# The dense expert layer of a two-layer vision tower: units of two blocks with half of the routing ahead, and loops written out

## The chip, the cores and the metric

One NeuronCore of a Trainium2 chip runs the whole program in one launch. The metric is device time in microseconds (us), the median of three executions; lower is better. Engines are named as in the profile: PE is TensorE (its weight loads are PEld), DVE is VectorE, ACT is ScalarE, POOL is GpSimd, SP is SyncE, whose queue issues transfers. Each has its own queue of instructions and works it off in order; semaphores tie the queues together.

## The reference

64 images of 128 x 128 become 64 tokens each (two levels of Haar wavelets, resized to 8 x 8, and a 7 x 64 matrix), 4096 tokens of 64 features in all. Two layers follow, each an attention and a top-2 layer of eight experts. The change lies mostly in the expert layer of the first:

```python
x = x + y @ wo.T                                # causal attention, 4 heads, ahead of it
flat = _rmsnorm(x, ln2_w).reshape(-1, Cx)       # v * rsqrt(mean(v * v) + 1e-6) * w
probs = jax.nn.softmax(flat @ router_w.T, axis=-1)
tp, ti = jax.lax.top_k(probs, TOPK)             # 2 of 8
tp = tp / (jnp.sum(tp, axis=-1, keepdims=True) + 1e-09)
weights = jnp.sum(tp[..., None] * jax.nn.one_hot(ti, NE, dtype=flat.dtype), axis=1)
out = jnp.zeros_like(flat)
for e in range(NE):                             # hidden 170 each
    hh = jax.nn.silu(flat @ w1[e].T) * (flat @ w3[e].T)
    out = out + weights[:, e:e + 1] * (hh @ w2[e].T)
return x + out.reshape(Bx, Tx, Cx)
```

The second layer has a differential attention (two softmaxes subtracted, 8 heads) with a gate, and experts of hidden 682.

## The kernel before

Tokens lie in 32 tiles of 128 (NT), or 8 groups of 512 (NG). The program is a chain of stages, one after the other, each with its own queue order on every engine: tokens and a norm, a linear attention, a norm, the causal attention, `dense()`, a norm, the differential attention, its gate, the routing of the second layer and its experts.

`dense()` (lines 1448 to 1803) computes all eight experts for every token and weighs each hidden unit by the token's weight for its expert, zero for six of the eight. The 8 x 170 hidden units are 11 blocks (BLOCKS0): eight of 128 rows, then 126, 126 and 84. A step s is one block of one group, 88 in all. For it TensorE runs `up` (L1506, L1507: two matmuls for the gate and two for the linear half, since features and weights are split into f16 high and low parts, into PSUM banks s%2 and 2+s%2) and a spread matmul (L1515), which copies the weights of the tokens, 16 rows (8 experts, high and low part), to the rows of the block, into bank 4+s%2. ScalarE takes the SiLU (L1737), VectorE multiplies it with the linear half (`gate`, L1671). Then the product is weighed: an even block by VectorE straight from PSUM (L1680), an odd one by GpSimd (L1792) from a copy of the spread that ScalarE makes (L1745). Two fp32 matmuls of `down` (L1530, L1534) sum the even blocks into rows 0 to 63 and the odd ones into rows 64 to 127 of bank 6, three steps behind `up` (LAG). When a group is done, ScalarE copies that bank (L1751), TensorE adds the halves (`fold`, L1547, bank 7) and VectorE adds the result to the residual H (`add`, L1685).

Features and routing are made for a pair of groups (8 tiles) at a time: square (ScalarE), sum and scale (VectorE, L1614 to L1620), power (GpSimd), `turn` (transposes, L1559), copies and the f16 split (L1625), fp32 `logits` (L1565), softmax and top-2 in some 20 small VectorE steps, and `weights` (the transpose of the weights, L1575). The first pair's come ahead of the loop (the run-in); those of the other three stand among the steps of the pair before, at places written out by hand. Turns, logits, weights and folds share bank 7 and wait for each other's readers.

The causal attention ahead goes in 16 units of two tiles; VectorE's part of a unit ends with `add` (L848), the residual in X2 and H. GpSimd has nothing to do there. The linear attention, the differential attention and its gate have hardware loops (`Fori`) on their engines; inside them TensorE and GpSimd wait through a helper, `wait_apart`, that copies the counts into registers and adds one wait on a semaphore that has long been set.

## Time and profile before

| | |
|---|---|
| three executions | 1010.34, 1010.13, 1004.42 us; median 1010.13 |
| profiled execution | 1006.75 us; its span, first to last instruction, 1004.9 us |
| mean granted TensorE clock | 0.859 |
| busy, share of the span | PE 77%, PEld 53%, DVE 59%, ACT 40%, POOL 34% |

The two numbers of the profiled execution differ by what lies around its instructions. Times in rows are microseconds from the start of the span, unless marked ns. A busy engine is one with an instruction running; matmuls are pipelined, so a busy PE isn't PE at its peak. The granted clock is a share of full speed; 1.00 is 2.4 GHz, 0.50 is 1.2 GHz, and a value between is a mix in time. In brackets stands an idle time and what ended it.

### The profile page before, as it was taken

The page shows a single profiled execution, that of the slowest core. Times are in us where ns is not written, and L with a number is a line of the kernel's source. Part 1 is how long each engine was busy: PE and PEld are TensorE (multiplying, and loading weights), DVE is VectorE, ACT ScalarE, POOL GpSimd, SP SyncE. Part 2 cuts the span into 40 slices and gives each one's busy share as a digit, 9 for nine tenths or more (in the row PEclk, how much of TensorE's full clock was granted, in tenths as well). Part 3 has the DMA queues.
Part 4 walks back from the last instruction along what each step waited for, and adds up shares of the span by engine and source line. Part 5 has one row for each costly group of instructions (what it writes and reads, how often), then busy time and mean ns, then how long its engine had stood idle before and what let it go on. Part 6 is the DMA issues. An engine that isn't in the chain of part 4 may idle for free. (4 is left out here: it accounts for less than half of the span.)

```text
span 1004.9 us, 18688 instructions
## 1 busy us (share of the span) xinstructions
PE 775.2 (77%) x6201; PEld 528.8 (53%) x6201; DVE 591.3 (59%) x1294; ACT 402.1 (40%) x719; POOL 344.6 (34%) x297
## 2 busy tenths in 40 slices
PE   6927389948898999937999967724206999999991
PEld 5516236633333333325777745513204999999991
DVE  2365846636666664565999974474633555555553
ACT  0332224425455544444777744321122333333330
POOL 4020500003232322341666670057772333333331
PEclk9869589958899989977999998755557999999996
DMA  9310033300000000004444530030161110110106
GB/s 272 88 48 6 1 45 46 38 1 1 1 0 1 1 1 1 0 8 64 63 69 62 72 43 1 0 127 27 38 204 31 27 28 24 27 29 24 27 15 131
DMA packets 134721, 42.44 MB, mean 42 GB/s; under 512 B 119022, under 2 KB 130414, under 8 KB 134638
## 3 DMA queue, kind: packets, MB, share of 16 engines
q1 hardware_dynamic: 123950, 34.29, 17.9%
q0 software_dynamic: 4608, 4.79, 1.4%
q10 hardware_dynamic: 6096, 2.47, 1.0%
q8 instruction: 42, 0.69, 0.3%
q14 instruction: 25, 0.20, 0.1%
HBM read 22.05 MB, written 7.96 MB: 30 GB/s over the span
## 5 line engine op out<-in xcount | busy, mean ns | idle before, releaser
L1320 POOL DMA_INDIRECT outs<-x_yg,x_yid x80 | 76.8, 960 | 152.5 <-DVE x_yg L1421 140.3
L1380 PE MATMUL PS<-w,x_hid 128*128 x960 | 126.0, 270 | 0.6 <-DVE x_xs L1410 0.6
L1334 ACT ACTIVATE x_sil<-PS 128x512 f32<-128x512 f32 x120 | 71.7, 597 | 131.7 <-PE PS L1366 131.5
L1380 PEld LDWEIGHTS PS<-w,x_hid 128*128 128x128 f32 x960 | 119.4, 191 | 4.4 <-issue 0.8
L1792 POOL TENSOR_TENSOR d_hwo<-d_tq,d_wb 128x512 f32<-128x512 f32 (+1 forms) x40 | 52.0, 1299 | 154.2 <-ACT d_wb L1745 100.4
L1365 PE MATMUL PS<-x_xs,whi 128*128 128x256 f16 x440 | 103.1, 274 | 1.0 <-DVE x_xs L1410 1.0
L1671 DVE TENSOR_TENSOR d_tq<-d_sil,PS 128x512 f32<-128x512 f32 (+2 forms) x88 | 60.4, 686 | 72.4 <-ACT d_sil L1737 63.5
L1366 PE MATMUL PS<-x_xs,wlo 128*128 128x256 f16 x440 | 102.7, 273 | 0.0
L1429 DVE TENSOR_TENSOR x_hid<-x_sil,PS 128x512 f32<-128x512 f32 x80 | 55.1, 688 | 67.2 <-ACT x_sil L1334 67.1
L1737 ACT ACTIVATE d_sil<-PS 128x512 f32<-128x512 f32 (+2 forms) x88 | 52.6, 598 | 87.8 <-PE PS L1507 87.8
L1117 POOL DMA_INDIRECT rows<-ROW,r_pos x64 | 66.6, 1041 | 26.4 <-issue 18.6
L1506 PE MATMUL PS<-d_xs,whi 128*128 128x512 f16 (+2 forms) x176 | 71.5, 406 | 0.1
L1507 PE MATMUL PS<-d_xs,wlo 128*128 128x512 f16 (+2 forms) x176 | 69.9, 397 | 0.0
L1530 PE MATMUL PS<-d_hwe,w 128*64 128x512 f32 (+2 forms) x96 | 53.8, 646 | 0.0
L1901 PE MATMUL PS<-KB,e_q 64*64 64x256 f32 x544 | 44.9, 403 | 9.0 <-DMA KB<-e_kq 6.6
L1365 PEld LDWEIGHTS PS<-x_xs,whi 128*128 x440 | 47.2, 107 | 8.0 <-issue 1.3
L1506 PEld LDWEIGHTS PS<-d_xs,whi 128*128 128x128 f16 (+2 forms) x176 | 19.3, 110 | 57.1 <-issue 24.5
L1954 DVE TENSOR_REDUCE e_mx<-PS 128x8 f32<-128x512 f32 x66 | 42.2, 681 | 11.7 <-PE PS L1901 11.7
L2021 ACT ACTIVATE e_eT<-PS 128x512 f32<-128x512 f32 x64 | 34.9, 595 | 35.4 <-PE PS L1907 35.4
L1534 PE MATMUL PS<-d_hwo,w 128*64 128x512 f32 (+1 forms) x80 | 45.4, 653 | 0.0
L1366 PEld LDWEIGHTS PS<-x_xs,wlo 128*128 x440 | 43.0, 98 | 3.6
L2009 ACT ACTIVATE e_sc<-e_sc 128x512 f32<-128x512 f32 x66 | 39.6, 640 | 10.9 <-DVE e_sc L1957 10.5
(309 smaller groups left out, 1598.5 us busy)
## 6 DMA issues: line engine op xcount, KB each, us to landing
KB<-in_w SPq DMA_DIRECT2D x8, 704.0 KB, 5.2
KB<-e_kq SPq DMA_DIRECT2D x72, 64.0 KB, 2.8
VBE<-e_vs SPq DMA_DIRECT2D x36, 128.0 KB, 3.7
IM<-in_x SPq DMA_DIRECT2D x8, 512.0 KB, 10.9
x_xt<-rows SPq DMA_DIRECT2D x41, 66.0 KB, 2.0
KB<-c_kq SPq DMA_DIRECT2D x64, 32.0 KB, 2.1
KB<-outs SPq DMA_DIRECT2D x8, 256.0 KB, 5.0
w<-in_w SPq DMA_DIRECT2D x1, 1536.0 KB, 7.8
```

The source lines that it names most:

```text
L1117: nc.gpsimd.indirect_dma_start(out=rows_dram, out_offset=bass.IndirectOffsetOnAxis(ap=pos[:, i, t:t + 1], axis=0), in_=ROW[:, i, t, :], in ...
L1320: nc.gpsimd.indirect_dma_start(out=out_dram, out_offset=bass.IndirectOffsetOnAxis(ap=yid[:, a, b:b + 1], axis=0), in_=yg[:, a, b, :], in_o ...
L1334: nc.scalar.activation(sil[:, q % PAIRS], PS[:, 2 * (q % PAIRS), :], ACT.Silu, scale=1.0 / WSCALE).then_inc(sil_ok, 1)
L1365: nc.tensor.matmul(o, whi[:, bass.ds(at, P)], xs[:, n % UN], start=True, stop=False)
L1366: last = nc.tensor.matmul(o, wlo[:, bass.ds(at, P)], xs[:, n % UN], start=False, stop=True)
L1380: last = nc.tensor.matmul(PS[:, outputs(n), b * C:(b + 1) * C], hid_t[0:rows, q % PAIRS, v * ETOK + b * P:v * ETOK + (b + 1) * P], w2[0:ro ...
L1429: last = nc.vector.tensor_tensor(hid_t[:, w], sil[:, w], PS[:, 2 * w + 1, :], ALU.mult)
L1506: nc.tensor.matmul(PS[0:rows, bank, :], WHI0[:, col:col + rows], xs[:, g // 2 % 2, tok], start=True, stop=False)
L1507: nc.tensor.matmul(PS[0:rows, bank, :], WLO0[:, col:col + rows], xs[:, g // 2 % 2, tok], start=False, stop=True).then_inc(ok, 1)
L1530: last = nc.tensor.matmul(PS[0:C, OUT, :], W20[0:rows, 2 * m, :], hwe[0:rows, (g * NEV + m) % 3], start=(m == 0), stop=(m == NEV - 1))
L1671: tt(tq[0:rows, s % 3], sil[0:rows, s % 2], PS[0:rows, 2 + s % 2, :], ALU.mult).then_inc(t_ok, 1)
L1737: nc.scalar.activation(sil[0:rows, s % 2], PS[0:rows, s % 2, :], ACT.Silu, scale=1.0 / WSCALE).then_inc(sil_ok, 1)
```

## The change

Units. A unit is two blocks, or the last one alone: six a group, 48 in all, with `down` two units behind. In a unit stand `up` of the first block, both spread matmuls, `up` of the second. The spreads read rows 0 to 15 and rows 64 to 79 of the weights and of SEL0 (which gets 80 rows) and go into banks 4 and 5. VectorE does gate and weighing of both blocks, four products a unit; ScalarE's copy and GpSimd's product are gone. The next unit's spreads wait for both weighings of the unit before.

Halves. Features of all 4096 tokens are made and kept in f16 before the first unit. Square, power and scale move to GpSimd and the mean square to VectorE inside the causal attention, for 28 of the 32 tiles; the last four are done in the run-in. ScalarE writes the high part straight from PSUM, and VectorE subtracts it there. Routing goes by two halves of 16 tiles, with logits from the f16 parts and the router's weights split likewise. Of half 0 all is done in the run-in; of half 1 logits, shift and exponential are, and its other 19 small VectorE steps stand behind units 1, 2, 4, 6, 7 and 8. `weights` of groups 4 to 7 stand in units 16, 17, 22 and 23, and wait for an `add`. The weights tile `wh` gets 80 columns, zeroed by a memset at the start. `outputs` (the copy of bank 6) goes ahead of the SiLUs of a group's third unit, `fold` behind its fourth, `add` behind its fifth.

Loops. The `Fori` loops of the linear attention, the differential attention and the gate become written-out loops, and `wait_apart` loses its copies and its extra wait.

The diff, cut: first the parts outside `dense()`.

```diff
+FEATURES_LEFT = 4
...
-SEL0 = tile(top, "SEL0", [2 * NE, ALL0], F16)
+SEL0 = tile(top, "SEL0", [C + 2 * NE, ALL0], F16)
...
 def wait_apart(eng, *waits):
-    counts = [eng.snap(eng.to_reg(n)) for n in waits[1::2]]
-    eng.wait_ge(consts_ok, 1)
-    for what, n in zip(waits[0::2], counts):
+    for what, n in zip(waits[0::2], waits[1::2]):
         eng.wait_ge(what, n)
...
-            with dve.Fori(0, NG // NB) as it:
+            for it in range(NG // NB):
...
+            def mean_square(n):
+                m = ssq[:, n * UT:(n + 1) * UT]
+                dve.wait_ge(sqr_ok, n + 1)
+                nc.vector.tensor_reduce(m, sqr[:, n % 2], op=ALU.add, axis=AX.X).then_inc(ssq_ok, 1)
+                dve.wait_ge(ssq_ok, n + 1)
+                nc.vector.tensor_scalar(m, m, 1.0 / C, RMS_EPS, ALU.mult, ALU.add).then_inc(var_ok, 1)
...
+                if n >= 2:
+                    mean_square(n - 2)
...
+            def square(n):
+                x2 = X2[:, n * UT:(n + 1) * UT]
+                pool.wait_ge(x2_ok, n + 1)
+                if n >= 2:
+                    pool.wait_ge(ssq_ok, n - 1)
+                nc.gpsimd.tensor_tensor(sqr[:, n % 2], x2, x2, ALU.mult).then_inc(sqr_ok, 1)
+            def scale(n):
+                part = slice(n * UT, (n + 1) * UT)
+                pool.wait_ge(var_ok, n + 1)
+                nc.gpsimd.tensor_tensor(rstd[:, part], ssq[:, part], NHALF[:, 0:UT], ALU.pow).then_inc(rstd_ok, 1)
+                pool.wait_ge(rstd_ok, n + 1)
+                pool.wait_ge(h_ok, n + 1)
+                nc.gpsimd.tensor_tensor(X2[:, part], X2[:, part], bc(rstd[:, part], C), ALU.mult).then_inc(f_ok, 1)
+            for n in range(NU - FEATURES_LEFT // UT):
+                square(n)
+                if n >= 1:
+                    scale(n - 1)
+            scale(NU - FEATURES_LEFT // UT - 1)
+            pool.wait_ge(f_ok, NU - FEATURES_LEFT // UT)
...
+    HT = NT // 2
+    HG = NG // 2
+    LAG = 2
+    UG = (NB0 + 1) // 2
+    NU = NG * UG
+    LEFT = 64
+    FL = FEATURES_LEFT
...
+        xs = tile(ctx, "d_xs", [P, NTOK], F16)
...
+        wh = tile(ctx, "d_wh", [P, NT, LEFT + 2 * NE], F16)
+        wT = tile(ctx, "d_wT", [LEFT + 2 * NE, NTOK], F16)
...
+        tq = tile(ctx, "d_tq", [P, 2, 2, GTOK])
...
+        def blocks(u):
+            g, m = divmod(u, UG)
+            return [(v, 2 * m + v, u if v == 0 else g * (NB0 - UG) + m) for v in range(2) if 2 * m + v < NB0]
...
+        def ahead(u, v):
+            return u if v == 0 else u // UG * (NB0 - UG) + u % UG
...
```

Then `dense()`, its new functions and orders alone; the bodies of `logits` and of most routing steps are left out.

```diff
+    def up(u, v, j, i):
+        g = u // UG
         at, rows = BLOCKS0[j]
+        if u == 0 and v == 0:
+            pe.wait_ge(xs_ok, NG)
+        if v == 0 and u % UG == 0:
             pe.wait_ge(xs_ok, g + 1)
+        for bank, col, free, ok in ((v, at, sil_ok[v], up1_mm[v]), (2 + v, ALL0 + at, t_ok[v], up3_mm[v])):
+            if i >= 1:
+                pe.wait_ge(free, i)
+            nc.tensor.matmul(PS[0:rows, bank, :], WHI0[:, col:col + rows], xs[:, tok[g]], start=True, stop=False)
+            nc.tensor.matmul(PS[0:rows, bank, :], WLO0[:, col:col + rows], xs[:, tok[g]],
                              start=False, stop=True).then_inc(ok, 1)
+    def spread(u):
+        g = u // UG
+        if u % UG == 0:
             pe.wait_ge(wT_ok, g + 1)
+        if u == 0:
+            pe.wait_ge(shift_ok, 2)
+        if u >= 1:
+            pe.wait_ge(hwe_ok, u)
+        if ahead(u, 1) >= 1:
+            pe.wait_ge(hwo_ok, ahead(u, 1))
+        for v, j, i in blocks(u):
+            at, rows = BLOCKS0[j]
+            k0 = v * LEFT
+            last = nc.tensor.matmul(PS[0:rows, 4 + v, :], SEL0[k0:k0 + 2 * NE, at:at + rows], wT[k0:k0 + 2 * NE, tok[g]],
+                                    start=True, stop=True)
+        last.then_inc(wb_mm, 1)
+    def down(u):
+        g, m = divmod(u, UG)
         if m == 0 and g >= 1:
             pe.wait_ge(out_ok, g)
+        pe.wait_ge(hwe_ok, u + 1)
+        for v, j, i in blocks(u):
+            if v == 1:
+                pe.wait_ge(hwo_ok, i + 1)
+        for v, j, i in blocks(u):
             rows = BLOCKS0[j][1]
+            last = nc.tensor.matmul(PS[v * C:(v + 1) * C, OUT, :], W20[0:rows, j, :], (hwe, hwo)[v][0:rows, i % 3],
+                                    start=(m == 0), stop=(j >= NB0 - 2))
         last.then_inc(dn_mm, 1)
     def fold(g):
         pe.wait_ge(out_ok, g + 1)
+        if g > HG - 3:
+            pe.wait_ge(wT_ok, min(HG + 2 * (g - HG + 3), NG))
+        if g >= 1:
             pe.wait_ge(h_ok, g)
         for t in range(GT):
             last = nc.tensor.matmul(PS[:, MISC, t * C:(t + 1) * C], oT[:, t * P:(t + 1) * P], k("fold")[:, 0:C], start=True, stop=True)
         last.then_inc(y_mm, 1)
+    def turn(g):
+        if g >= 4:
+            pe.wait_ge(xs_ok, g - 3)
+        if (g + 1) * GT > NT - FL:
+            pe.wait_ge(f_ok, 4)
         for t in range(GT):
+            last = nc.tensor.transpose(PS[0:C, g % 4, t * P:(t + 1) * P], X2[:, g * GT + t], ident)
         last.then_inc(zT_mm, 1)
...
+    def weights(g):
+        bank = MISC if g >= HG else OUT + g % 2
+        pe.wait_ge(wh_ok, g // HG + 1)
+        if g >= HG:
+            pe.wait_ge(wT_ok, g)
+            pe.wait_ge(h_ok, (g - HG) // 2 + 2)
+        elif g >= 2:
+            pe.wait_ge(wT_ok, g - 1)
         for t in range(GT):
+            last = nc.tensor.matmul(PS[0:LEFT + 2 * NE, bank, t * P:(t + 1) * P], wh[:, g * GT + t], IDH[:], start=True, stop=True)
         last.then_inc(w_mm, 1)
+    for g in range(HG):
+        turn(g)
     logits(0)
+    for g in range(HG, NG):
+        turn(g)
+    logits(1)
+    for g in range(HG):
+        weights(g)
+    for u in range(NU + LAG):
+        g, at = divmod(u, UG)
+        if u < NU:
+            for v, j, i in blocks(u):
+                up(u, v, j, i)
+                if v == 0:
+                    spread(u)
+        if u >= LAG:
+            down(u - LAG)
+        if at == 3 and 1 <= g < NG:
+            fold(g - 1)
+        if at in (4, 5) and g in (2, 3):
+            weights(HG + 2 * (g - 2) + at - 4)
     fold(NG - 1)
 @block.vector
         ins.then_inc(step_ok, 1)
         dve.wait_ge(step_ok, taken[0])
+    def low(g):
+        dve.wait_ge(hi_ok, g + 1)
+        tt(xs[C:P, tok[g]], PS[0:C, g % 4, :], xs[0:C, tok[g]], ALU.subtract).then_inc(xs_ok, 1)
...
+    def first(h):
+        step(stt(out=w[:, h], in0=sh[:, h], scalar=0.0, in1=over(k("first"), HT), op0=ALU.is_equal, op1=ALU.mult))
+        step(red(wm[:, h], w[:, h], op=ALU.max, axis=AX.X))
+        step(tt(one1[:, h], w[:, h], bc(wm[:, h], NE), ALU.is_equal))
...
+    def gate(v, j, i):
+        rows = BLOCKS0[j][1]
+        dve.wait_ge(sil_ok[v], i + 1)
+        dve.wait_ge(up3_mm[v], i + 1)
+        tt(tq[0:rows, v, i % 2], sil[0:rows, v], PS[0:rows, 2 + v, :], ALU.mult).then_inc(t_ok[v], 1)
+    def weigh(u, v, j, i):
+        rows = BLOCKS0[j][1]
+        dve.wait_ge(t_ok[v], i + 1)
+        dve.wait_ge(wb_mm, u + 1)
         if i >= 3:
+            dve.wait_ge(dn_mm, u - 2 if v == 0 else (i - 3) // (NB0 - UG) * UG + (i - 3) % (NB0 - UG) + 1)
+        tt((hwe, hwo)[v][0:rows, i % 3], tq[0:rows, v, i % 2], PS[0:rows, 4 + v, :], ALU.mult).then_inc((hwe_ok, hwo_ok)[v], 1)
     def add(g):
         dve.wait_ge(y_mm, g + 1)
         h = H[:, g * GT:(g + 1) * GT]
         tt(h, h, PS[:, MISC, 0:GT * C].rearrange("p (t c) -> p t c", c=C), ALU.add).then_inc(h_ok, 1)
+    nc.vector.memset(wh[:], 0.0).then_inc(zero_ok, 1)
+    dve.wait_ge(zero_ok, 1)
+    router_weights()
+    last_mean_square()
+    for g in range(HG):
+        low(g)
+    shift(0)
+    first(0)
+    for g in range(HG, HG + 2):
+        low(g)
+    second(0)
+    for g in range(HG + 2, NG):
+        low(g)
+    pair(0)
+    dve.wait_ge(exp_ok, 1)
+    share(0)
+    norm(0)
+    parts(0)
+    shift(1)
+    for u in range(NU):
+        g, at = divmod(u, UG)
+        for v, j, i in blocks(u):
+            gate(v, j, i)
+            weigh(u, v, j, i)
+        if u == 1:
+            first(1)
+        if u == 2:
+            second(1)
+        if u == 4:
+            pair(1)
+        if u == 6:
+            dve.wait_ge(exp_ok, 2)
+            share(1)
+        if u == 7:
+            norm(1)
+        if u == 8:
+            parts(1)
+        if at == 4 and g >= 1:
+            add(g - 1)
     add(NG - 1)
 @block.scalar
 def _(act):
+    def high(g):
+        act.wait_ge(zT_mm, g + 1)
+        nc.scalar.activation(xs[0:C, tok[g]], PS[0:C, g % 4, :], ACT.Copy).then_inc(hi_ok, 1)
...
+    def weights(g):
+        bank = MISC if g >= HG else OUT + g % 2
+        act.wait_ge(w_mm, g + 1)
+        nc.scalar.activation(wT[:, tok[g]], PS[0:LEFT + 2 * NE, bank, :], ACT.Copy).then_inc(wT_ok, 1)
+    def silu(v, j, i):
+        rows = BLOCKS0[j][1]
+        act.wait_ge(up1_mm[v], i + 1)
+        if i >= 1:
+            act.wait_ge(t_ok[v], i)
+        nc.scalar.activation(sil[0:rows, v], PS[0:rows, v, :], ACT.Silu, scale=1.0 / WSCALE).then_inc(sil_ok[v], 1)
     def outputs(g):
+        act.wait_ge(dn_mm, (g + 1) * UG)
         if g >= 1:
             act.wait_ge(y_mm, g)
         nc.scalar.activation(oT[:], PS[:, OUT, :], ACT.Copy, scale=1.0 / WSCALE ** 2).then_inc(out_ok, 1)
+    for g in range(HG):
+        high(g)
     exponential(0)
+    for g in range(HG, NG):
+        high(g)
+    exponential(1)
+    for g in range(HG):
+        weights(g)
+    for u in range(NU):
+        g, at = divmod(u, UG)
+        if at == 2 and g >= 1:
+            outputs(g - 1)
+        for v, j, i in blocks(u):
+            silu(v, j, i)
+        if at == 5 and g in (2, 3):
+            weights(HG + 2 * (g - 2))
+        if at == 0 and g in (3, 4):
+            weights(HG + 2 * (g - 3) + 1)
     outputs(NG - 1)
 @block.gpsimd
 def _(pool):
+    def last_features():
+        x2 = X2[:, NT - FL:]
+        nc.gpsimd.tensor_tensor(sqr[:], x2, x2, ALU.mult).then_inc(f_ok, 1)
+        pool.wait_ge(f_ok, 2)
+        nc.gpsimd.tensor_tensor(frms[:], fsum[:], NHALF[:, 0:FL], ALU.pow).then_inc(f_ok, 1)
+        pool.wait_ge(f_ok, 3)
+        nc.gpsimd.tensor_tensor(x2, x2, bc(frms[:], C), ALU.mult).then_inc(f_ok, 1)
+    last_features()
```

## Rows read from the trace of the kernel before

**Rows 1.** Windows: us, busy time (x count) of each engine, PEclk, DMA share, GB/s.

```profile
229.60:427.30 197.70, 190.24 (x769) 66.74 (x768) 121.68 (x227) 99.46 (x167) 56.87 (x43) 0.95 0.00 1
```

**Rows 2.** Groups by line, VectorE, the unit loop (229.6 to 426.3).

```profile
L1671 DVE TENSOR_TENSOR d_tq<-d_sil,PS 128x512 f32<-128x512 f32 (+2 forms) x88 | 60.4, 686 | 72.4 <-ACT d_sil L1737 63.5 <-PE PS L1507 8.7
...
L1685 DVE TENSOR_TENSOR H<-H,PS 128x256 f32<-128x256 f32 x7 | 2.9, 414 | 0.0
```

**Rows 3.** Timeline, all engines, two steps of the last group.

```profile
418.14 0.39 PE L1506 MATMUL PS<-d_xs,whi 128*128 128x512 f16 x1
...
418.37 0.38 PE L1507 MATMUL PS<-d_xs,wlo 128*128 128x512 f16 x1
...
418.78 0.60 ACT L1737 ACTIVATE d_sil<-PS 128x512 f32<-128x512 f32 x1 [1.70 <-PE PS L1507]
...
419.11 0.39 PE L1515 MATMUL PS<-d_wT,SEL 16*128 16x512 f16 x1
419.41 0.69 DVE L1671 TENSOR_TENSOR d_tq<-d_sil,PS 128x512 f32<-128x512 f32 x1 [0.89 <-ACT d_sil L1737]
...
419.43 0.43 PE L1506 MATMUL PS<-d_xs,whi 128*126 128x512 f16 x1
...
420.79 0.64 PE L1530 MATMUL PS<-d_hwe,w 128*64 128x512 f32 x1
...
421.80 0.43 PE L1506 MATMUL PS<-d_xs,whi 128*126 128x512 f16 x1
```

**Rows 4.** Timeline, PE: a fold, a transpose of weights, a pair's logits.

```profile
261.87 1.10 PE L1547 MATMUL PS<-KC,d_oT 128*128 128x64 f32 x8 [0.82 <-ACT d_oT L1751]
...
270.56 0.59 PE L1575 MATMUL PS<-IDH,d_wh 128*16 128x128 f16 x4 [1.71 <-DVE d_wh L1662]
...
303.96 1.95 PE L1565 MATMUL PS<-RW,d_fT 64*128 64x8 f32 x16
```

**Rows 5.** Timeline, PE: score matmuls of the second and of the first attention.

```profile
479.45 1.11 PE L1901 MATMUL PS<-KB,e_q 64*64 64x256 f32 x16
...
184.85 1.08 PE L747 MATMUL PS<-KB,c_qf 128*64 128x256 f32 x8
```

**Rows 6.** Timeline, VectorE and GpSimd, the first steps of the loop.

```profile
232.27 0.69 DVE L1671 TENSOR_TENSOR d_tq<-d_sil,PS 128x512 f32<-128x512 f32 x1 [4.57 <-ACT d_sil L1737]
233.00 0.69 DVE L1680 TENSOR_TENSOR d_hwe<-d_tq,PS 128x512 f32<-128x512 f32 x1
...
234.64 1.27 POOL L1792 TENSOR_TENSOR d_hwo<-d_tq,d_wb 128x512 f32<-128x512 f32 x1 [20.81 <-ACT d_wb L1745]
235.01 0.92 DVE L1616 TENSOR_SCALAR d_ssq<-d_ssq 128x8 f32<-128x8 f32 x1
```

**Rows 7.** Groups by line, VectorE, the causal attention from 145 to 203.

```profile
L848 DVE TENSOR_TENSOR H<-H,X 128x128 f32<-128x128 f32 x13 | 3.8, 292 | 0.4
...
L835 DVE RECIPROCAL c_rs<-PS 128x8 f32<-128x8 f32 x14 | 2.9, 208 | 16.5 <-PE PS L767 16.5
```

**Rows 8.** Windows of 5 us in the unit loop.

```profile
230.00:235.00 5.00, 5.00 (x15) 1.32 (x13) 2.66 (x4) 4.43 (x7) 0.36 (x1) 0.69 0.00 0
...
270.00:275.00 5.00, 4.44 (x13) 1.52 (x13) 2.41 (x6) 1.06 (x2) 1.26 (x1) 0.56 0.00 0
275.00:280.00 5.00, 5.00 (x20) 1.79 (x18) 1.32 (x2) 2.26 (x4) 1.27 (x1) 0.76 0.00 0
```

**Rows 9.** Timeline, the run-in of the dense stage.

```profile
214.61 1.06 PE L1559 MATMUL PS<-KC,X 128*64 128x128 f32 x4 [5.07 <-DVE X L1620]
...
230.35 1.28 ACT L1737 ACT_TABLE_LOAD   x1
```

**Rows 10.** Groups by line, VectorE, the differential attention (447.3 to 605).

```profile
L1964 DVE RECIPROCAL e_rs<-PS 128x16 f32<-128x16 f32 x32 | 8.1, 253 | 6.7 <-PE PS L1914 6.7
...
L1980 DVE MEMSET e_sq<- 128x1024 f32 x1 | 0.9, 912 | 0.7 <-PEq L457 0.7
```

**Rows 11.** Timeline, GpSimd, the differential attention: the first of eight powers.

```profile
475.08 5.44 POOL L2032 TENSOR_TENSOR e_OR<-e_var,NHALF 128x32 f32 x1
```

## What the change does to the time: a prediction

> **What bounds the kernel now.** I read the windows by stage first [rows 1]. The dense stage's unit loop, 229.6 to 427.3, takes 197.7 us of the span of 1004.9; TensorE counts as busy for 190.2 us of it, at a mean granted clock of 0.95, VectorE for 121.7, GpSimd for 56.9. Nearly all of the change lies there. The reader is to see in the groups by line [rows 2] that VectorE isn't the limit: its 88 gate products are 60.4 us, and the 72.4 us of idle time before them is a wait for SiLUs, whose chain starts on TensorE. The timeline [rows 3] then gives the beat of two blocks. Block 8 starts at 418.14, its second matmul 0.23 later, its spread matmul at 419.11, block 9 at 419.43, the pair's down matmuls at 420.79, the next block at 421.80: 3.66 us a pair.
>
> An account of the loop in TensorE time tests this reading: 40 pairs of 3.65 (146.0), 8 single blocks of 1.28 + 1.00 (18.2), seven folds of 1.10 (7.7), three logits of 1.9 (5.7) [rows 4], six turns and six weight transposes of about 0.5 (6): 183.6 us. A mean clock of 0.95 from levels of 2.4 and 1.2 GHz means that a tenth of the 197.7 us ran at the lower one, which costs 9.9 more. That is 193.5 of 197.7; the rest is waits. So the loop is TensorE in its written order plus clock falls, and a gain must come from these.
>
> **The unit on TensorE.** The new order for two blocks is four up matmuls of block v0, both spread matmuls, four up matmuls of v1, two down matmuls of the unit before last. By the spacings of [rows 3] they start at 0, 0.22, 0.44, 0.66; spread at 0.97; v1 at 1.28 to 1.94; down at 2.27; the next unit at 3.27. This takes the two spreads as side by side: they contract 16 rows each, one on partitions 0 to 15, the other on 64 to 79, into different banks. The nearest rows say that row halves overlap: 16 records with 64 rows, on the two halves in turn, take 1.11 us, 8 records of the same width over all 128 rows 1.08 us [rows 5]. If they don't overlap it is 0.22 more a pair. Bounds 0 and +8.8 us; I take 0, by those rows. Units: 40 x 3.27 + 8 x 2.28 = 149.0 us.
>
> **VectorE's share.** It now weighs both blocks: four products a unit. A product that waits for the one before it starts 0.73 us after it, and one lasts 0.69 [rows 6]: 2.84 us a unit, under TensorE's 3.27. The order in time matters more, because the spread of unit u+1 waits for the last weighing of unit u, and behind it in TensorE's queue stand v1's up matmuls and the down matmuls. From unit start: ScalarE's SiLU begins 0.41 after the second up matmul (0.63), lasts 0.60, the gate follows by 0.03 (1.27) [rows 3]; four products end at 4.11; the spread wants to start at 3.27 + 0.97 = 4.24. It just fits, with 0.13 less a hand-over of some 0.06. Any VectorE work put into a unit beyond its idle 0.43 us therefore stalls TensorE. Half 1's routing puts 19 small steps behind units 1 to 8: at 0.30, by 128-element steps of 0.29 in the attention stage [rows 7], 5.7 us, less six units' idle 0.43: 3.1 us. ScalarE's copy of the outputs (0.60, as a SiLU) stands ahead of a SiLU in seven units: 0.25 each beyond what the idle time takes, 1.8. GpSimd's 40 products and ScalarE's 40 copies go; they were off the path. They did hold VectorE up: its small step at 235.01 lasted 0.92 us and ended as GpSimd's product ended, at 235.91 [rows 6]. That stops in the loop.
>
> **What else stays in TensorE's loop.** Seven folds (7.7) and four weight transposes (2.0). The transposes for groups 4 and 6 wait for an add that VectorE does at the end of the same unit, at 4.11 + 0.42 [rows 2] = 4.53, while TensorE is there at 3.27: 1.3 us twice, with the next unit's matmuls queued behind: 2.7. The first units run at the low clock, as now: 5 us at 0.69 [rows 8], 1.5. Logits (5.7) and turns (3) leave the loop, and on ScalarE all Exp table loads and three of four SiLU ones. For the clock: TensorE waited 0.82 us at 261.87 and stayed at 2.4 GHz; it waited 1.71 us at 270.56 [rows 4], and the ten us from 270 stand at 0.56 and 0.76 [rows 8], a loss of 3.4. The two waits of 1.3 lie between; I count one fall, 3.4. Sum: 149.0 + 3.1 + 1.8 + 7.7 + 2.0 + 2.7 + 1.5 + 3.4 = 171.2, against 197.7: **-26.5 us**.
>
> **The run-in.** Now some 22 us, from the stage's start at 210.2 to the first gate at 232.27 [rows 6]. Square, sum, power and scale ahead of the first turn at 214.61 [rows 9] go, since all but four tiles arrive scaled. New on VectorE is a memset of 2560 two-byte values: by the one of 1024 four-byte values in 0.91 us [rows 10], 1.1 by bytes or 2.3 by elements; then about 1.5 of router and mean-square steps. GpSimd's part for the last four tiles ends near 217, before turn 7 needs it. Four turns of 1.06 [rows 9] end at 214.9, four subtractions of 0.69 at 216.0 to 217.2, logits some half a us later. Then routing for 16 tiles and four more subtractions, about 9.8 us, to 226.3 or 227.5, four copies of 0.60 on ScalarE, the table load of 1.28 [rows 9] and a SiLU: first gate at 231.4 to 232.6. I take **-0.5 us**, -1.5 to +1.
>
> **The attention stage ahead of it.** VectorE gets 14 mean squares of two steps, each at most 0.29 and a gap: 0.6; GpSimd squares, powers and scalings. VectorE waits there for TensorE for 16.5 us over 14 units [rows 7], so TensorE's order sets the pace and most of it is covered; uncovered it is 8. Besides, GpSimd's products can hold up VectorE's residual add, as at 235.01. I take **+1**, 0 to +8. GpSimd's last scaling ends, by the same steps, with the stage.
>
> **Loops written out.** In the second layer's attention VectorE waits 6.7 us in all for the weighing matmuls [rows 10], whose own waits now come without register steps: that is the most that can be saved. The loop's restarts show no cost: GpSimd's power stands at 475.08 and seven more times, 16.33 to 16.37 us apart, whether a restart lies between or not [rows 11]. I take **-3**, 0 to -6.7, and **-1** for the two small loops. A loss from loading code is excluded, since the first pass has the same period. The Trainium skill (Runtime: NRT & Kernel Launch, Instruction fetch mechanics) says that a taken branch breaks sequential prefetch and can stall for the target page, so that kernels prefer unrolling; by that rule three restarts would give something back here, by the even period they give nothing, and the sum goes by the period.
>
> **Sum.** -26.5 - 0.5 + 1 - 3 - 1 = -30.0 on the profiled execution of 1006.75: 976.75. That execution lies 3.4 below the median of three and 2.3 above their lowest, so I put **977 us**.
>
> **Rivals.** (a) The spreads run one after the other: +8.8, 986. For: no row has 16-row matmuls on two halves. (b) VectorE paces the unit. The slack of 0.07 us is gone with 0.1 more at each of the four hand-overs; the unit is then 3.65 as now, and the gain is only what left the loop: +15.2, 992. Against: 2.84 is under 3.27. The Trainium skill (TensorEngine Tiling, PSUM Bottleneck) speaks against the change here: once tiling speeds TensorE up, emptying PSUM may become the limit, and ScalarE and VectorE should share it. The change takes the odd blocks' reads from ScalarE; by that rule (b) is what happens, and the rows deny it by a hair. (c) All covers hold, no clock fall, the whole 6.7 in the second attention, nothing added in the first: 968. (d) Slower: the clock. If the new waits (spread for VectorE, weights for the add) let it fall and TensorE's broken beat doesn't bring it back, each unit costs 3.27 more; from ten units on the change loses. A third of the 48 units gives +52, 1029. For: one wait of 1.71 us was enough for a fall; against: the clock was back within ten us. (e) It doesn't do what it says: (b), and the gains in the run-in and the written-out loops fail with the first attention's full 8: 1001.
>
> **How the numbers follow.** Chances: forecast with its neighbours from 970 to 984 0.45, (a) 0.14, (b) 0.20, (c) 0.09, (e) 0.07, (d) 0.05. The range of 8 in 10 goes from 963, beyond (c) by what is left of the small terms' bounds, to 993, just beyond (b). About 1% (10 us) is what a measurement tells from no change; the forecast, (a), (b) and (c) are faster by more, 0.87 with a rounding for misjudged small terms; (e) is within it, 0.08; (d) 0.05.
>
> **What would show it.** Right: from one unit's first up matmul to the next 3.3 us; the two spreads starting within 0.05 us; VectorE some 2.85 busy a unit; the loop near 171 us; granted clock 1.00 but for the start and one short stretch after unit 16. Spreads 0.22 apart mean (a); spreads that wait for a weighing in most units mean (b). I am wrong altogether if the run-in is longer by several us, since its chain is put together from many short steps, or if GpSimd's chain slows the first attention.

## The result and the profile after

The changed kernel takes 973.72 us (median of four, 969.51 to 974.64) against 1010.24 (median of four): a ratio of 0.9643, 95% interval 0.9597 to 0.9689. The forecast was 977 from 963 to 993. The profiled execution has a span of 972.8 us against 1004.9.

Windows of the changed kernel (columns as in [rows 1]), cut at VectorE records that both kernels have: the first attention from its first record to its last combination, from there to the first gate product, from there to the next norm, and the gate stage from its first product to the router:

```profile
126.50:210.84 84.34, 75.73 (x664) 44.29 (x664) 51.80 (x135) 29.80 (x63) 21.30 (x40) 0.90 0.33 39
210.84:235.24 24.40, 16.09 (x130) 11.19 (x130) 15.37 (x45) 9.37 (x17) 3.33 (x5) 0.57 0.01 2
235.24:399.41 164.17, 157.06 (x690) 52.76 (x688) 125.09 (x203) 58.27 (x99) 0.00 (x0) 1.00 0.00 1
...
574.41:617.94 43.53, 34.08 (x224) 27.30 (x224) 21.71 (x24) 20.36 (x25) 0.00 (x0) 0.89 0.00 1
```

The third row answers to [rows 1]: the clock is 1.00 where it was 0.95, VectorE has 125.1 us of work in a shorter loop, GpSimd none. Between the same records the kernel before took 82.34, 26.13, 197.68 and 46.95 us; its row for the last of them:

```profile
606.04:652.99 46.95, 36.59 (x224) 29.24 (x224) 21.90 (x25) 21.27 (x26) 0.00 (x0) 0.83 0.00 1
```

The timeline of a plain unit, one that holds the copy of a group's outputs:

```profile
342.49 0.39 PE L1542 MATMUL PS<-d_xs,whi 128*128 128x512 f16 x1
...
342.59 0.60 ACT L1800 ACTIVATE d_oT<-PS 128x512 f32<-128x512 f32 x1 [0.84 <-PE PS L1575]
...
343.13 0.60 ACT L1794 ACTIVATE d_sil<-PS 128x512 f32<-128x512 f32 x1
...
343.46 0.39 PE L1560 MATMUL PS<-d_wT,SEL 16*128 16x512 f16 x2
343.76 0.69 DVE L1718 TENSOR_TENSOR d_tq<-d_sil,PS 128x512 f32<-128x512 f32 x1 [0.53 <-ACT d_sil L1794]
343.78 0.39 PE L1542 MATMUL PS<-d_xs,whi 128*128 128x512 f16 x1
...
344.42 0.60 ACT L1794 ACTIVATE d_sil<-PS 128x512 f32<-128x512 f32 x1 [0.69 <-PE PS L1543]
344.48 0.69 DVE L1726 TENSOR_TENSOR d_hwe<-d_tq,PS 128x512 f32<-128x512 f32 x1
...
345.09 0.68 DVE L1718 TENSOR_TENSOR d_tq<-d_sil,PS 128x512 f32<-128x512 f32 x1
...
345.76 0.39 PE L1542 MATMUL PS<-d_xs,whi 128*128 128x512 f16 x1
345.80 0.69 DVE L1726 TENSOR_TENSOR d_hwo<-d_tq,PS 128x512 f32<-128x512 f32 x1
```

From 342.49 to 345.76 are 3.27 us; two steps took 3.66 [rows 3]. Both spreads stand in one record of 0.39 us (x2), as long as one. The last weighing of a unit starts as the next unit does.

Where TensorE waits is told by its groups by line over the loop, 235.2 to 394:

```profile
L1560 PE MATMUL PS<-d_wT,SEL 16*128 16x512 f16 (+2 forms) x86 | 18.7, 393 | 3.4 <-DVE d_hwo L1726 3.3
...
L1618 PE MATMUL PS<-IDH,d_wh 128*80 128x128 f16 x16 | 1.6, 223 | 2.2 <-DVE H L1731 2.2
```

Spreads wait 3.4 us for a weighing, in units 1 to 4 and 8, counted from 0 (1.26, 0.93, 0.27, 0.57, 0.27). The first two waits come ahead of any routing step that could cause them, as the timeline of both engines shows:

```profile
238.12 0.39 PE L1560 MATMUL PS<-d_wT,SEL 16*128 16x512 f16 x2 [1.26 <-DVE d_hwo L1726]
...
240.44 0.69 DVE L1726 TENSOR_TENSOR d_hwo<-d_tq,PS 128x512 f32<-128x512 f32 x1
241.04 0.28 DVE L1681 SCALAR_TENSOR_TENSOR d_w<-d_sh,KC 128x128 f32<-128x128 f32 x1
241.27 0.39 PE L1560 MATMUL PS<-d_wT,SEL 16*128 16x512 f16 x2 [0.93 <-DVE d_hwo L1726]
```

The step at 241.04 is the first of half 1's routing, and the weighing that the spread at 241.27 waits for stands ahead of it. Units 0 and 1 have no `down`, so that TensorE is through with them before VectorE's four products are. Weight transposes wait 2.2 for the adds, twice 1.12.

### The profile page after: what moved, and what is told of

It reads as the page before. It is cut to its first block and busy times, and to the rows that moved or that the text cites. A ratio compares the mean times of both kernels' runs of the same rounds, so it can differ in the third digit from the quotient of the medians.

```text
span 972.8 us, 17583 instructions
## 1 busy us (share of the span) xinstructions
PE 748.9 (77%) x6201; PEld 519.1 (53%) x6201; DVE 604.3 (62%) x1307; ACT 363.3 (37%) x658; POOL 313.8 (32%) x298
## 3 DMA queue, kind: packets, MB, share of 16 engines
q10 hardware_dynamic: 6096, 2.47, 1.0%
## 5 line engine op out<-in xcount | busy, mean ns | idle before, releaser
L1152 POOL DMA_INDIRECT rows<-ROW,r_pos x64 | 70.1, 1095 | 26.4 <-issue 18.6
L1542 PE MATMUL PS<-d_xs,whi 128*128 128x512 f16 (+2 forms) x176 | 68.7, 390 | 0.0
L1543 PE MATMUL PS<-d_xs,wlo 128*128 128x512 f16 (+2 forms) x176 | 67.2, 382 | 0.0
L525 POOL TENSOR_TENSOR e_ln_rstd<-e_ln_var,NHALF 128x8 f32<-128x8 f32 x4 | 6.9, 1728 | 184.2 <-DVE e_ln_var L475 184.2
L1575 PE MATMUL PS<-d_hwe,w 128*64 128x512 f32 (+2 forms) x96 | 51.0, 616 | 0.0
L2065 POOL TENSOR_TENSOR e_OR<-e_var,NHALF 128x32 f32<-128x32 f32 x8 | 43.5, 5440 | 0.0
```

Of the source, the lines that this page charges most:

```text
L1152: nc.gpsimd.indirect_dma_start(out=rows_dram, out_offset=bass.IndirectOffsetOnAxis(ap=pos[:, i, t:t + 1], axis=0), in_=ROW[:, i, t, :], in ...
L1542: nc.tensor.matmul(PS[0:rows, bank, :], WHI0[:, col:col + rows], xs[:, tok[g]], start=True, stop=False)
L1543: nc.tensor.matmul(PS[0:rows, bank, :], WLO0[:, col:col + rows], xs[:, tok[g]], start=False, stop=True).then_inc(ok, 1)
L1575: last = nc.tensor.matmul(PS[v * C:(v + 1) * C, OUT, :], W20[0:rows, j, :], (hwe, hwo)[v][0:rows, i % 3], start=(m == 0), stop=(j >= NB0 - 2))
```

## The experiments

In what follows "the loop" is the time from the first gate product to the last: 192.18 us before, 158.71 after.

**The two spreads.** Both read the same rows:

```diff
-                            k0 = v * LEFT
+                            k0 = 0
```

> Both spread matmuls of a unit read rows 0 to 15, instead of one of them rows 64 to 79. Theory of the prediction (TensorE's written order is the pace, the two spreads run side by side on the row halves): a unit of two blocks goes from 3.27 to about 3.49 us, 40 of them cost 8.6, the time is 981 to 983 us, and the second spread starts 0.2 us behind the first. Rival (VectorE's chain is the pace, or row halves do not matter): units stay at 3.27 and the time at 974.

978.94 us (977.75 to 981.8). TensorE's timeline in two units:

```profile
343.27 0.39 PE L1542 MATMUL PS<-d_xs,whi 128*128 128x512 f16 x1
...
344.24 0.60 PE L1560 MATMUL PS<-d_wT,SEL 16*128 16x512 f16 x2
344.77 0.39 PE L1542 MATMUL PS<-d_xs,whi 128*128 128x512 f16 x1
...
346.74 0.39 PE L1542 MATMUL PS<-d_xs,whi 128*128 128x512 f16 x1
```

The pair of spreads lasts 0.60 instead of 0.39, the unit 3.47 instead of 3.27, and the loop 166.92: 8.2 us more. TensorE's written order is the pace in these units, and the two spreads on row halves do overlap. The medians differ by less, 5.2; the loop is what the edit touches.

**Who weighs, in the new order.** ScalarE copies the spread and GpSimd multiplies, as before the change:

```diff
-                            pe.wait_ge(hwo_ok, ahead(u, 1))
+                            pe.wait_ge(wb_ok, ahead(u, 1))
...
-                            weigh(u, v, j, i)
+                            if v == 0:
+                                weigh(u, v, j, i)
...
                             silu(v, j, i)
+                            if v == 1:
+                                spread_copy(u, j, i)
...
+                        nc.gpsimd.tensor_tensor(hwo[0:rows, i % 3], tq[0:rows, v, i % 2], wb[0:rows, i % 2], ALU.mult).then_inc(hwo_ok, 1)
```

> The new order of units, but odd blocks are weighed as before: ScalarE copies the spread, GpSimd multiplies. Theory (the gain is TensorE's order, not who weighs): units stay at 3.27 us, the waits for a weighing in units 1 to 8 shrink since VectorE has a product less, 971 to 974 us. Rival (the gain needs VectorE's weighing straight from PSUM): the chain of a copy of 0.60 and a product of 1.28 comes late, units go back towards 3.66, up to 989 us.

965.95 us (965.39 to 967.41), ratio to before 0.9571 (0.9530 to 0.9612). Units stay at 3.27; the waits of TensorE in the loop, groups by line as above:

```profile
L1562 PE MATMUL PS<-d_wT,SEL 16*128 16x512 f16 (+2 forms) x86 | 18.7, 394 | 0.3
L1620 PE MATMUL PS<-IDH,d_wh 128*80 128x128 f16 x16 | 1.6, 223 | 0.8 <-DVE H L1735 0.8
```

3.4 + 2.2 us of waits have become 0.3 + 0.8, 4.5 less, and the loop is 154.13, 4.6 less. About half of it is the loop's start: from the first gate product to the third unit's spread it is 3.65 us instead of 6.03 (235.24 to 241.27 above), 2.4 less. The two units with weight transposes give 1.4 (each 4.02 instead of 4.74 from spread to spread), and some 0.8 is left for the units behind routing steps. So VectorE's weighing of the second block costs 4.6 us, in units where TensorE has no `down` or VectorE something else to do, and nothing in plain units. Beside the changed kernel on one chip:

> The changed kernel as it is, beside the next two on one chip. Expected again at 970 to 975 us; a span whose first norm starts at 56.4 instead of 59.5 would show that those 3 us belong to the execution and not to the change.

> The new order with odd blocks weighed by GpSimd, again. If the 4.6 us between the first and the last gate are all that differs, 4 to 5 us under the run beside it; if the difference of 8 between the medians was of the kernels, 7 to 8.

971.97 (967.98 to 975.94) and 965.89 (965.49 to 968.19), ratios to before 0.9613 (0.9572 to 0.9654) and 0.9563 (0.9527 to 0.9599); loops of 158.71 and 154.21. The medians differ by 6.1, of which the loop explains 4.5; the other 1.6 have no place that the traces agree on. The first norm of the changed kernel started at 59.01 again, so that this execution doesn't settle the 3 us at the start. Two experiments below whose instructions up to there are the same (a step behind the weighing, a longer wait) start it at 56.57 and 56.64.

**Who weighs, in the old order.** The kernel before with this part of the change alone:

```diff
-                            pe.wait_ge(wb_ok, odds(s - 2) + 1)
+                            pe.wait_ge(hwo_ok, odds(s - 2) + 1)
...
                             weigh(s)
+                        else:
+                            weigh_odd(s)
```

> The kernel before, its order kept, but VectorE weighs the odd blocks straight from PSUM too; ScalarE's copies and GpSimd's products are gone. Theory (TensorE's written order is the pace, who weighs is off the path): a pair of steps stays at 3.66 us, VectorE's small routing steps get shorter without GpSimd beside them, 1005 to 1011 us. Rival 1 (freeing ScalarE and GpSimd is a good part of the gain): 995 to 1003 us. Rival 2 (in the old order a product more stands ahead of the next gate, and TensorE waits for gates): slower, up to 0.69 a pair, 1038 us.

1011.95 against 1010.07 on that chip, ratio 1.0032 (0.9989 to 1.0075), loop 192.10. From its timeline, two steps:

```profile
424.55 0.39 PE L1506 MATMUL PS<-d_xs,whi 128*128 128x512 f16 x1
...
426.55 0.69 DVE L1692 TENSOR_TENSOR d_hwo<-d_tq,PS 128x512 f32<-128x512 f32 x1
...
428.21 0.43 PE L1506 MATMUL PS<-d_xs,whi 128*126 128x512 f16 x1
```

3.66 us as before, with VectorE weighing the odd block at 426.55. The loop as a whole is as long too, although its three waits ahead of weight transposes grew from 1.70 or 1.71 to 2.47; what gave that back was not separated. VectorE's weighing of odd blocks is worth nothing in the old order and costs in the new one.

The run also shows what GpSimd's products did to VectorE. Groups by line over the loop, before and then here:

```profile
L1635 DVE TENSOR_TENSOR d_w<-d_prob,d_m 128x64 f32<-128x64 f32 x6 | 4.5, 745 | 0.2
...
L1635 DVE TENSOR_TENSOR d_w<-d_prob,d_m 128x64 f32<-128x64 f32 x6 | 1.3, 225 | 0.2
```

Without GpSimd's products (and ScalarE's copies) this step takes 225 ns instead of 745, and that of L1616 171 instead of 836; that it is the products is read from [rows 6], where step and product end together. In the new order with GpSimd weighing the same shows: one routing step of 128x128 takes 1380 ns there and 283 in the changed kernel, and yet that loop is the shorter one.

**VectorE's margin.** One more step in each two-block unit from unit 9 on, ahead of the last weighing or behind it:

```diff
                             gate(v, j, i)
+                            if u >= 9 and v == 1:
+                                tt(sh2[:].rearrange("p h t e -> p (h t e)"), sh[:].rearrange("p h t e -> p (h t e)"), sh[:].rearrange("p h t e -> p (h t e)"), ALU.add)
                             weigh(u, v, j, i)
```

> The changed kernel with one more VectorE step of 128x256 (0.41 us, 0.35 behind a step that it does not depend on) between the gate and the weighing of each second block, from unit 9 on; its result is not used. The margin of the spread over the last weighing was forecast at 0.07 us a unit. Theory of the prediction (VectorE work behind the margin is paid in full by TensorE): a plain unit goes from 3.27 to about 3.55 us, 33 units cost some 9, 983 us. Rival from the changed kernel's rows (a spread waits for the weighing of the unit before, so a delay comes back only every second unit, and the margin over two units is 0.18): (0.35 - 0.18) / 2 = 0.09 a unit, 3 us in all, 977.

> The same step of 128x256 behind the last weighing of each two-block unit from unit 9 on, where VectorE waits 0.53 us for the next SiLU. Theory (what counts is what stands ahead of the last weighing, not VectorE's busy time): units stay at 3.27 us, 974. Rival (busy time counts, 2.84 + 0.35 near the unit's 3.27): the same loss as with the step ahead of the weighing.

Ahead: 974.37 us (two executions), loop 161.29, units of 3.36 to 3.39. Behind: 971.75 (two), loop 159.39, units of 3.27. The medians lie within 2 us of the changed kernel's and settle nothing; loop and units do. The timeline of the first:

```profile
299.30 0.39 PE L1560 MATMUL PS<-d_wT,SEL 16*128 16x512 f16 x2
...
299.62 0.39 PE L1542 MATMUL PS<-d_xs,whi 128*128 128x512 f16 x1
...
300.26 0.60 ACT L1796 ACTIVATE d_sil<-PS 128x512 f32<-128x512 f32 x1 [0.81 <-PE PS L1543]
...
300.89 0.69 DVE L1718 TENSOR_TENSOR d_tq<-d_sil,PS 128x512 f32<-128x512 f32 x1
301.50 0.42 DVE L1757 TENSOR_TENSOR d_sh<-d_sh 128x256 f32<-128x256 f32 x1
...
301.83 0.68 DVE L1726 TENSOR_TENSOR d_hwo<-d_tq,PS 128x512 f32<-128x512 f32 x1
...
302.66 0.39 PE L1560 MATMUL PS<-d_wT,SEL 16*128 16x512 f16 x2
```

Here a chain of one unit sets the beat: spread, the second block's `up` 0.32 later, its SiLU at 0.96, its gate at 1.59, the weighing at 2.53, the next spread at 3.36. Without the step the weighing follows its gate by 0.71 (345.09 to 345.80) instead of 0.94, so that the chain is some 3.13 long, against 3.27 of TensorE's own: a margin of 0.12 to 0.14. The plain unit's own rows give 0.10: there the second gate, at 345.09, comes 0.61 after the weighing before it, its SiLU having ended at 345.02; the last weighing ends at 346.49, a spread starts 0.15 after such an end (302.51 to 302.66), and the next one starts at 346.73. The rival's number for a unit came out (0.09), its mechanism (a delay that comes back every second unit) didn't: the chain closes in one unit, and the added step delays the weighing by 0.23 rather than 0.35. Behind the last weighing the same step costs nothing in a plain unit (its 0.7 us in the loop stand in the two waits for an add): place counts, not busy time.

**The clock.** Four more dependent steps ahead of the adds of units 16 and 22:

```diff
+                        if at == 4 and g in (2, 3):
+                            for _ in range(4):
+                                step(tt(sh2[:].rearrange("p h t e -> p (h t e)"), sh[:].rearrange("p h t e -> p (h t e)"), sh[:].rearrange("p h t e -> p (h t e)"), ALU.add))
                         if at == 4 and g >= 1:
```

> The changed kernel with four dependent VectorE steps of 128x256 ahead of the adds of units 16 and 22, so that TensorE's wait ahead of the weight transposes grows from 1.12 to about 3.0 us, twice. Theory (a wait of this size lets the clock fall, as the one of 1.71 at 270.56 before): 3.7 of waits and 3.4 for each fall, 984 us, and windows of 10 us behind the waits show a granted clock of 0.5 to 0.8. Rival (TensorE was busy enough around them, as with the waits of 1.12): 3.7 of waits alone, 977, clock 1.00.

The profiled execution took 977.62, the other one 991.96, too far apart for their median to tell theory from rival. The loop of the first is 166.90, 8.2 more; that its whole time is only 3.1 above that of the changed kernel's profiled execution is scatter outside the loop. TensorE's timeline, and windows of 5 us around the waits:

```profile
292.49 0.62 PE L1618 MATMUL PS<-IDH,d_wh 128*80 128x128 f16 x4 [2.95 <-DVE H L1731]
292.90 0.63 PE L1542 MATMUL PS<-d_xs,whi 128*84 128x512 f16 x1
293.33 0.63 PE L1543 MATMUL PS<-d_xs,wlo 128*84 128x512 f16 x1
```

```profile
290.00:295.00 5.00, 2.51 (x9) 1.16 (x9) 2.29 (x7) 1.01 (x2) 0.00 (x0) 0.73 0.00 0
295.00:300.00 5.00, 5.00 (x17) 1.50 (x17) 1.77 (x3) 0.67 (x2) 0.00 (x0) 0.59 0.02 3
...
320.00:325.00 5.00, 5.00 (x20) 1.52 (x19) 2.05 (x3) 1.28 (x4) 0.00 (x0) 0.70 0.00 0
```

After a wait of 2.95 us matmuls stand 0.43 apart instead of 0.22. By their mean clocks the first two windows hold 6.8 us at 1.2 GHz, and the one behind the second wait 3.0. Of the 8.2 us, 2 x 1.83 are longer waits; the two falls cost the other 4.5. After the changed kernel's waits of 1.12 and 1.26 the clock stayed at 1.00.

The length of a wait doesn't decide it, though. TensorE and windows of the kernel before, then of the run in which VectorE weighs in the old order:

```profile
322.57 0.39 PE L1575 MATMUL PS<-IDH,d_wh 128*16 128x128 f16 x4 [1.70 <-DVE d_wh L1662]
320.00:325.00 5.00, 3.30 (x17) 1.14 (x15) 3.67 (x12) 2.26 (x4) 2.03 (x2) 1.00 0.00 0
355.00:360.00 5.00, 5.00 (x15) 1.16 (x14) 1.29 (x4) 2.19 (x4) 1.26 (x1) 0.66 0.01 3
...
382.35 0.39 PE L1575 MATMUL PS<-IDH,d_wh 128*16 128x128 f16 x4 [2.47 <-DVE d_wh L1662]
380.00:385.00 5.00, 2.65 (x13) 0.99 (x13) 4.36 (x13) 1.06 (x2) 0.00 (x0) 1.00 0.00 0
```

A wait of 1.70 us left the clock at 1.00 where one of 1.71 went with a fall [rows 4], and one of 2.47 left it there too (of three such waits in each of the two traces, two went with a fall). Near 356 it fell with no wait ahead of it: the last wait of half a us or more had ended at 322.57, and a pair's logits had run from 352.84 for 1.95 us. So both long waits of this experiment went with a fall, but no length that separates falls from none comes out of these runs.

**The features in the first attention.** Its square, power, scale and mean square of 28 tiles are left out:

```diff
-                        if n >= 2:
-                            mean_square(n - 2)
...
-                    for n in range(NU - FEATURES_LEFT // UT):
-                        square(n)
-                        if n >= 1:
-                            scale(n - 1)
```

> The changed kernel without the feature steps in the causal attention (square, power, scale on GpSimd and mean square on VectorE of 28 tiles are left out, so the experts and the router see features that are not normalised). Theory (VectorE's mean squares stand ahead of the next softmax and lengthen the stage by the 2.0 us that the traces differ by): 971.7 us, and the pair of units goes from 8.84 back to 8.66 us. Rival (the 2.0 us are transfers, or waits that differ between executions): 974, and the stage stays 2 longer.

971.95 us (969.62 to 979.62). From the first unit's combination to the last the attention takes 62.62 us; it is 64.79 in the changed kernel and 62.80 before. Two units are 8.67 apart here, 8.84 in the changed kernel (VectorE's timeline, this run and then the changed kernel):

```profile
173.53 0.29 DVE L840 TENSOR_TENSOR c_y<-PS,c_rs 128x128 f32<-128x128 f32 x1
...
182.20 0.29 DVE L840 TENSOR_TENSOR c_y<-PS,c_rs 128x128 f32<-128x128 f32 x1
...
168.29 0.29 DVE L840 TENSOR_TENSOR c_y<-PS,c_rs 128x128 f32<-128x128 f32 x1
...
177.13 0.29 DVE L840 TENSOR_TENSOR c_y<-PS,c_rs 128x128 f32<-128x128 f32 x1
```

The feature steps cost some 1.5 us in this stage by the beat: 0.17 on each of four or five pairs in its middle, and 0.7 to 0.9 on the last. The stage's total scatters as much as that: 63.03 to 64.79 us in the eight traces with these steps behind the adds, 61.36 to 62.80 in the four with none. In the medians the price can't be told.

**Loops written out, alone.** The kernel before with all its `Fori` replaced and the plain `wait_apart`:

```diff
-                    with pe.Fori(0, NT // TB) as it:
+                    for it in range(NT // TB):
```

> The kernel before with the loops of the linear attention, the differential attention and the gate written out and the plain waits, nothing else. Theory of the prediction: 4 us less, 1006, of which 3 in the differential attention. What the changed kernel's trace suggests instead: also about 4 less, but the differential attention's 132.6 us between the first and the last softmax unchanged, the gate stage 3.4 shorter, the linear attention 0.6 longer. Rival: these are differences between executions, and the time is that of before, 1010, with the gate stage at 47 us.

1002.97 us (median of 12) against 1010.21 (17), ratio of the means 0.9957 (0.9929 to 0.9985): 4.3 us, as the forecast's sum had it (the medians differ by 7.2), though mostly not in its place. Between the first and the last softmax the second attention takes 131.72 (132.57 before, 132.63 after the change), which scatters too much to tell. Its beat does tell: GpSimd's powers [rows 11], before and then in this run:

```profile
491.44 5.44 POOL L2032 TENSOR_TENSOR e_OR<-e_var,NHALF 128x32 f32 x1
...
474.40 5.44 POOL L2030 TENSOR_TENSOR e_OR<-e_var,NHALF 128x32 f32<-128x32 f32 x1
...
490.63 5.44 POOL L2030 TENSOR_TENSOR e_OR<-e_var,NHALF 128x32 f32<-128x32 f32 x1
```

They stand 16.32 to 16.38 apart in both traces with loops and 16.22 to 16.24 in all twelve written out: 0.11 a period, some 0.9 over the attention. From the last softmax to the gate stage's first product it is 13.60 instead of 14.73 (14.33 in the other run with loops), and 13.60 to 13.62 in every run with written-out loops. The gate stage takes 43.36 instead of 46.95; over all runs 42.4 to 45.2 written out (twelve traces) and 45.59 and 46.95 with loops (two). Two things mix there: where the clock is 1.00 two adds to H stand 5.08 or 5.09 apart written out and 5.27 or 5.28 with loops, and the share of the stage at 1.2 GHz differs from execution to execution (mean clock 0.83 before, 0.89 after the change). Loops and register copies went together and were not run apart. Of the linear attention nothing can be said: from its first subtraction to the next norm it takes 24.3 to 27.2 written out, 25.1 and 28.5 with loops.

**What the runs point to.** GpSimd's weighing, with mean squares in pairs ahead of the odd units' combination, and weight transposes one unit later; then transposes one and two units later, as shown:

```diff
+                        if n >= 3 and n % 2 == 1:
+                            mean_square(n - 3)
+                            mean_square(n - 2)
                         combine(n)
...
+                        if at == 5 and g in (2, 3):
+                            weights(HG + 2 * (g - 2))
+                        if at == 1 and g in (3, 4):
+                            weights(HG + 2 * (g - 3) + 1)
```

> The new order with the odd blocks weighed by GpSimd, and two moves more: the mean squares of two units stand together ahead of the combination of each odd unit of the causal attention, where VectorE waits 1.57 us for TensorE, and the weight transposes of groups 4 to 7 stand one unit later, behind the adds that they wait for. Theory: the attention stage gets its 2.0 us back and the two waits of 0.39 go, 962 to 964 us. Rival (the mean squares only shift the wait): 965 to 966, as with GpSimd's weighing alone.

> GpSimd's weighing, the mean squares in pairs ahead of the odd combinations, and the weight transposes one and two units later, so that neither waits for an add nor for the copy of the other. Against GpSimd's weighing alone: 2 x 0.7 in the unit loop, 1 to 2 in the causal attention, 962 to 964 us. Rival: no difference that can be measured, 966.

The first has 965.73 us, a ratio of 0.9547 (0.9445 to 0.9649) and a loop of 154.59: one wait went, but the second transpose now waited for the copy of the first (3.80 us where a unit takes 3.27). The second has 965.40 us, 0.9551 (0.9515 to 0.9587), loop 153.29 and 63.15 in the attention. The loop gained 0.9 (forecast 1.4) and the attention 1.6 (1 to 2), with pairs of units at 8.67 again; beside 965.89 the total is the same within what can be measured, as the rival had it. On one chip the second beats the changed kernel, 965.40 against 971.97; the first's interval overlaps with the changed kernel's, and its loop is 4.1 shorter.

## Why the prediction was right, and where its terms were off

The forecast of -30.0 came out at -32.1 between the profiled spans (-36.5 between the medians), by its main mechanism: TensorE's written order at 3.27 us for two blocks. The terms differ more than the sum. Units and halves were not run apart, so how the loop's gain divides is an estimate from rows: 40 pairs 0.39 shorter are 15.6, the logits and turns that left it 8.7, and the time at 1.2 GHz that went some 9.9 as the prediction reckoned it; together 34.2 of 33.5. Why the clock no longer fell is not shown.

- **The loop:** -33.5, forecast -26.5. The units hold: 3.27, 2.33 for a single block (2.28), spreads side by side. Stalls of spreads come to 3.4 (3.1), but by luck: 2.2 of them stand in units 1 and 2, where the missing `down` lets VectorE's products set the pace, which the sum hadn't; behind routing steps only 1.1 remain. Folds lengthen a unit by 0.94 rather than 1.10. Weight transposes and their waits come to 3.3 (4.7). ScalarE's copies of outputs cost nothing (1.8): the copy at 342.59 ends as the SiLU becomes ready. The 1.5 for a start at the low clock fell ahead of the first gate: the window from 235.24 has a clock of 1.00. The clock fall that was counted (3.4) didn't come. The step from two rows, 0.82 and 1.71 [rows 4], to a rule by length had no ground: the same trace has a wait of 1.70 without a fall and a fall without a wait. Against [rows 1], 0.95 became 1.00.
- **VectorE's margin:** forecast 0.07, measured 0.10 to 0.14. Two errors nearly cancel in the forecast: its products end at 4.11, measured 4.00 (a gate that doesn't need the product before it follows after 0.61, not 0.73), and its hand-over of 0.06 is 0.15. A second chain, over the second block's SiLU, is about as long and wasn't drawn. Rival (b) fails by this margin, except in units 1 and 2. Rival (e), by its own terms, adds up to 1003 rather than 1001.
- **GpSimd's and ScalarE's odd blocks:** "they were off the path" is right for the old order (192.10 against 192.18), but the prediction didn't ask what keeping them would do in the new one: it would take away nearly all the stalls that it counted. That they held up VectorE's small steps is right (745 to 225 ns). The Trainium skill (TensorEngine Tiling (Array Packing), PSUM Bottleneck) would share the emptying of PSUM between ScalarE and VectorE; the runs bear it out, with 4.6 us, in the loop's first units and where VectorE has routing or an add besides, and not in plain units.
- **Run-in:** -1.7 (26.13 to 24.40), forecast -0.5, beyond its better bound of -1.5 by a little.
- **First attention:** +2.0 (some 1.5 of it by the beat), forecast +1 out of 0 to +8.
- **Loops written out:** the sum of -4 holds alone (-4.3), but its place was wrong. The -3 was to come out of the 6.7 us that VectorE waits for weighing matmuls; that wait is still 5.7 to 6.6 us written out. The rows give 0.9 inside the second attention's loop, 0.7 to 1.1 behind it, and in the gate stage 0.2 a group and what goes with the clock. The even period [rows 11] shows that a restart costs no more than any other place; it couldn't show what every period paid, 0.11 us.
- **Not forecast:** +3.3 at the start and +3.3 in the second layer's experts of this execution, where the change touches nothing. Runs with the same instructions there spread over the same range (first norm 56.2 to 60.1, experts 262.6 to 265.9), so this is scatter between executions; what it comes from was not tried.

So part of the closeness is luck: the loop gave 7 us more than its sum, scatter took 6.6 in the profiled execution, and within the loop the stalls met their number by another cause.

## What to carry to other kernels

Follow the tightest engine's written order at the spacings of the trace, then look for the chain that must close within one beat; extra work costs what it adds to that chain beyond the margin, wherever the engine's idle time may lie. Check the first and last rounds by themselves: where the tightest engine has less to do, another one sets the pace. When a change has several parts, run each alone in the old and in the new order: a part that does nothing in one can cost in the other. An engine that is off the path can still be worth its work, if the engine that would take it over has other duties in a few units. An even period says nothing of a cost that every round pays; compare it with a run without that cost.

## What was not expected of the hardware

TensorE idled 1.26, 1.12 and 1.12 us in the changed kernel with no fall of its granted clock; around waits of 2.95 and 2.96 it fell to 1.2 GHz, for some 7 and 3 us. Yet in the old order it fell around a wait of 1.71 and not around others of 1.70 and 2.47. Some small VectorE steps take three to five times as long beside GpSimd's products (745 against 225 ns, 836 against 171). A VectorE product that doesn't need the one before it starts 0.61 us after (344.48 to 345.09), one that does 0.72 (343.76 to 344.48), with a duration of 0.68 to 0.69 for both. Two matmuls of 16 rows on different row halves, into different banks, take the time of one, 0.39; on the same rows 0.60.
